# Edge-weighted aggregation of a GNN layer: denominators by TensorE in four column groups, a ring of 16 mask blocks, and a range's closing work placed later

**Profiler page.** The page is one execution under the profiler, slowest core; times in us unless marked ns, Lnnn a source line. Parts: engine busy times, 40 slices in busy tenths (PEclk is TensorE's granted clock), DMA queues, the critical chain, the costliest instruction groups (busy, mean ns, idle before and its releaser), DMA issues. The chain is left out here.

```text
span 5304.0 us, 48231 instructions
## 1 busy us (share of the span) xinstructions
PE 3694.0 (70%) x15080; PEld 1640.7 (31%) x15080; DVE 4034.1 (76%) x6578; ACT 858.6 (16%) x2423; POOL 3212.2 (61%) x3145
## 2 busy tenths in 40 slices
PE   1800246546555517998998599979899798878987
PEld 1300112212221203444443244433334343333433
DVE  4699477666665627888887688879888888879887
ACT  0100010000000006776765100010000100010000
POOL 5200336777777763343333477767777677767777
PEclk9555578778877759999999799989999899989998
DMA  9992364444444419999998444444444444444443
GB/s 368 408 416 108 86 174 163 135 123 140 132 137 129 129 33 200 192 194 191 191 192 166 131 141 141 137 117 148 127 134 135 130 134 128 134 138 136 141 132 99
DMA packets 364045, 846.82 MB, mean 160 GB/s; under 512 B 100487, under 2 KB 178029, under 8 KB 363613
## 3 DMA queue, kind: packets, MB, share of 16 engines
q0 software_dynamic: 140752, 316.84, 27.6%
q1 hardware_dynamic: 173646, 436.97, 23.3%
q10 hardware_dynamic: 49392, 89.94, 5.5%
HBM read 601.13 MB, written 242.36 MB: 159 GB/s over the span
## 5 line engine op out<-in xcount | busy, mean ns | idle before, releaser
L2357 PE MATMUL c_wide<-c_choice,c_parts 128*128 128x512 fp8e4 x8232 | 1878.5, 386 | 289.1 <-DVE c_odd L2442 140.0
L2231 POOL DMA_INDIRECT c_ring<-table,near x1288 | 1293.5, 1004 | 446.0 <-issue 318.2
L2357 PEld LDWEIGHTS c_wide<-c_choice,c_parts 128*128 128x128 bf16 x8232 | 794.4, 99 | 1344.0 <-DVE c_odd L2442 203.4
L2442 DVE TENSOR_TENSOR c_even<-c_even,c_wide 128x1024 f32<-128x1024 f32 x672 | 816.9, 1216 | 6.5 <-DVE c_far L2520 0.9
L2442 DVE TENSOR_TENSOR c_odd<-c_odd,c_wide 128x1024 f32<-128x1024 f32 x644 | 782.9, 1216 | 49.9 <-PE c_wide L2357 47.4
L1514 PE MATMUL a_wide<-a_choice,a_parts 128*128 128x512 fp8e4 (+1 forms) x2058 | 494.6, 391 | 366.7 <-DVE a_hidden L1597 347.4
L1919 PE MATMUL b_agg<-b_mass,b_h_row 128*128 128x512 f32 (+1 forms) x1372 | 591.7, 569 | 162.8 <-DMA b_mass<-masks 162.4
L1880 ACT ACTIVATE b_mass<-b_onehot,mask_r 128x128 f32<-128x128 bf16 x2058 | 625.5, 388 | 259.9 <-DVE b_onehot L1942 259.8
L1393 POOL DMA_INDIRECT a_ring<-table_a,near x430 | 466.6, 1085 | 288.4 <-issue 114.9
L1858 POOL DMA_DIRECT2D b_mass<-masks x343 | 296.6, 865 | 543.3 <-ACT b_mass L1880 525.0
L1400 POOL DMA_INDIRECT masks<-a_value,a_cell x430 | 477.2, 1110 | 131.1 <-issue 130.5
(11 more groups left out here) (337 smaller groups left out, 3163.3 us busy)
## 6 DMA issues: line engine op xcount, KB each, us to landing
c_choice<-chosen SPq DMA_DIRECT2D x196, 896.0 KB
masks<-n_zeros SPq DMA_DIRECT2D x196, 784.0 KB, 7.9
b_mass<-masks POOLq DMA_DIRECT2D x343, 448.0 KB, 7.6
a_pick_row<-picks ACTq DMA_DIRECT2D x343, 256.0 KB
chosen<-a_choice SPq DMA_DIRECT2D x49, 896.0 KB
c_ring<-table,near POOLq DMA_INDIRECT x1288
c_source<-table SPq DMA_DIRECT2D x28, 448.0 KB, 5.6
a_ring<-table_a,near POOLq DMA_INDIRECT x430
```

Of the source, the lines that this page charges most:

```text
L2231: pool.indirect_dma_start(ring[:, at + j, :], None, table1[layer % 2], bass.IndirectOffsetOnAxis(of_u[:, j:j + 1], 0)).then_inc(landed[n % ...
L2357: last = pe.matmul(wide[q][:, lo_c:hi_c], parts[:, s, part, :], choice[e][:, s % CHUNK, lo_c:hi_c], start=(part == 0), stop=(part == 2))
L2442: dve.tensor_tensor(side[:, :], side[:, :], found, ALU.max).then_inc(taken, 1)
```

**Timings so far.**

- Time, median of 3 runs: 5303.2 us (5301.42 to 5311.26)
- Profiled execution, span: 5304.0 us
- Aggregation stage: first to last mask DMA issued by POOL: 2000.9 to 2893.9 us
- Its busy shares, 2005 to 2900 us (895 us): PE 805.42, DVE 728.79, ACT 626.89, POOL 346.92 us
- Mean busy share of the 16 DMA engines there: 0.99
- Granted TensorE clock there, share of 2.4 GHz: 0.94

**Task.**

```
h    = relu(layernorm(x))                                   # 6250 x 128
xc, xn = h[row], h[col]                                     # 200000 edges
mask = sigmoid(relu(xc @ W1[:128] + xn @ W1[128:] + b1) @ W2 + b2)
seg_sum = segment_sum(mask, row)                            # denominator of each node
agg  = segment_sum(mask / (seg_sum[row] + 1e-9) * xn, row)
deg  = segment_sum(1, row)
emb  = where(deg > 0, 0.5*h + 0.5*agg, h)
x    = x + relu(emb @ Wl + bl)
```

**Change tried.**

1. The pile on DVE is gone (L1961, L1964, and with it `AHEAD`): DVE makes blocks and does closing work, and no longer waits for a mask DMA.
2. PE sums all 49 blocks. Four 32-wide column groups (`BANDS`) of the array take one block each: after every fourth block (and after the last, u = 48) `total_bands` issues the column sums of the group, each into 32 partitions of `totals`. The first block of a range uses a 128-wide weight (`ones_first`: ones in 32 columns, zeros in the rest), which starts the accumulation in all partitions.
3. ACT copies the four partial sums to SBUF (`copy_sums`, behind u = 7 of the next range), and PE adds them with a weight that picks one row of each band (`band_heads`) in `total_up`.
4. The ring has 16 blocks. Blocks come free four at a time, by PE alone (`free_by`).
5. Closing work moves: `total_up` stays behind u = 3 on PE, `copy_sums` stands ahead of u = 8 on ACT, `multiply` behind u = 14 on PE, `embed` behind u = 21 and `join` behind u = 34 on DVE, `finish` behind u = 34 on ACT, the row stores on POOL from u = 41. At the start of the stage DVE writes the constant weights (7 memsets).

```diff
-        M_RING = 8
+        M_RING = 16
         SCALED = 6
-        AHEAD = 4
-        FIN_AT = (3, 5, 8, 14)
-        ROWS_AT = 24
+        BANDS, BAND = 4, P // 4
+        SUMS_AT = 8
+        EMBED_AT, JOIN_AT = 21, 34
+        TOTAL_AT, MULTIPLY_AT = 3, 14
+        ROWS_AT = 41
...
+        def free_by(k):
+            return k // TILES * TILES + min(TILES, (k % TILES // BANDS + 1) * BANDS)
...
                 if k >= M_RING:
-                    eng.wait_ge(multiplied, k - M_RING + 1)
-                    if piled_by(k - M_RING):
-                        eng.wait_ge(piled, piled_by(k - M_RING))
+                    eng.wait_ge(multiplied, free_by(k - M_RING))
...
+                def copy_sums(cb):
+                    act.wait_ge(multiplied, (cb + 1) * TILES)
+                    if cb:
+                        act.wait_ge(totals_made, cb)
+                    act.copy(band_sums[:, :], totals[cb % 2][:, 0:RCOLS]).then_inc(sums_copied, 1)
...
                 def total_up(cb):
...
-                    pe.wait_ge(piled, (cb + 1) * len(PILED))
...
+                    pe.wait_ge(sums_copied, cb + 1)
                     for lo_c, hi_c in ((0, BANK), (BANK, RCOLS)):
-                        last = pe.matmul(totals[cb % 2][:, lo_c:hi_c], ones[:, :], pile[cb % 2][:, lo_c:hi_c],
-                                         start=not STRAIGHT, stop=True)
+                        last = pe.matmul(totals[cb % 2][:, lo_c:hi_c], band_heads[:, :], band_sums[:, lo_c:hi_c],
+                                         start=True, stop=True)
...
+                def total_bands(cb, first, count):
+                    for lo_c, hi_c in ((0, BANK), (BANK, RCOLS)):
+                        for u in range(first, first + count):
+                            g, e = u % BANDS, (cb * TILES + u) % M_RING
+                            if u == 0:
+                                last = pe.matmul(totals[cb % 2][:, lo_c:hi_c], ones_first[:, :], flat[e][:, lo_c:hi_c],
+                                                 start=True, stop=False)
+                            else:
+                                last = pe.matmul(totals[cb % 2][g * BAND:(g + 1) * BAND, lo_c:hi_c], ones[:, 0:BAND],
+                                                 flat[e][:, lo_c:hi_c], start=False, stop=(u >= TILES - BANDS),
+                                                 tile_position=(0, g * BAND))
+                            if lo_c:
+                                last.then_inc(multiplied, 1)
...
-                    if u in STRAIGHT:
-                        for lo_c, hi_c in ((0, BANK), (BANK, RCOLS)):
-                            last = pe.matmul(totals[cb % 2][:, lo_c:hi_c], ones[:, :], flat[e][:, lo_c:hi_c],
-                                             start=(u == STRAIGHT[0]), stop=(not PILED and u == TILES - 1))
-                    last.then_inc(multiplied, 1)
+                    if u % BANDS == BANDS - 1 or u == TILES - 1:
+                        first = u // BANDS * BANDS
+                        total_bands(cb, first, u + 1 - first)
...
-                for k in range(BLOCKS + AHEAD):
-                    if k < BLOCKS:
-                        heat(k)
-                        weigh_rest(k)
-                    done = k - AHEAD
...
-                    if u in PILED:
-                        heap(done)
-                    if cb and u == FIN_AT[1]:
+                for k in range(BLOCKS):
+                    cb, u = k // TILES, k % TILES
+                    heat(k)
+                    weigh_rest(k)
+                    if cb and u == EMBED_AT:
                         embed(cb - 1)
-                    if cb and u == FIN_AT[3]:
+                    if cb and u == JOIN_AT:
                         join(cb - 1)
```

More of the change, by code:

```diff
@@ L1734, in gnn @@
         BLOCKS = SELECTS
-        M_RING = 8
+        M_RING = 16
         SCALED = 6
-        AHEAD = 4
-        FIN_AT = (3, 5, 8, 14)
-        ROWS_AT = 24
+        BANDS, BAND = 4, P // 4
[3 more added lines that the diff above has]
+        ROWS_AT = 41
+        FINISH_AT = 41
         ROWS_STORED = 16 * RANGE
[L1741 to L1746, removed]
+        def free_by(k):
+            return k // TILES * TILES + min(TILES, (k % TILES // BANDS + 1) * BANDS)
         with ExitStack() as ctx:
@@ L1755, in gnn @@
             flat = [mass[e][:, :, :].rearrange("p c m -> p (c m)") for e in range(M_RING)]
-            pile = [sb(f"b_pile{e}", [P, RCOLS]) for e in range(2)]
+            band_sums = sb("b_band_sums", [P, RCOLS])
+            ones_first = sb("b_ones_first", [P, P])
+            band_heads = sb("b_band_heads", [P, P])
             h_t = [sb(f"b_h_t{e}", [P, RCOLS]) for e in range(2)]
@@ L1873, in finish @@
                     act.activation(h1[cb % 2][:, :, :], h1[cb % 2][:, :, :], ACT.Relu).then_inc(h1_made, 1)
+                def copy_sums(cb):
[3 more added lines that the diff above has]
+                    act.copy(band_sums[:, :], totals[cb % 2][:, 0:RCOLS]).then_inc(sums_copied, 1)
                 for k in range(BLOCKS):
                     cb, u, e = k // TILES, k % TILES, k % 3
+                    if cb and u == SUMS_AT:
+                        copy_sums(cb - 1)
                     act.wait_ge(hot, k + 1)
@@ L1882, in _ @@
                     last.then_inc(weighed_made, 1)
-                    if cb and u == FIN_AT[3] + AHEAD:
+                    if cb and u == JOIN_AT:
                         finish(cb - 1)
+                copy_sums(RANGES - 1)
                 finish(RANGES - 1)
@@ L1918, in _ @@
                     for lo_c, hi_c in ((0, BANK), (BANK, RCOLS)):
[L1919 to L1926 removed]
+                        pe.matmul(agg[cb % 2][:, lo_c:hi_c], h_row[:, u, :], flat[e][:, lo_c:hi_c],
+                                  start=(u == 0), stop=(u == TILES - 1))
+                    if u % BANDS == BANDS - 1 or u == TILES - 1:
+                        first = u // BANDS * BANDS
+                        total_bands(cb, first, u + 1 - first)
+                    if cb and u == TOTAL_AT:
                         total_up(cb - 1)
[L1928 removed]
+                    if cb and u == MULTIPLY_AT:
                         multiply(cb - 1)
@@ L1953, in weigh_rest @@
                     last.then_inc(rest_weighed, 1)
[L1955 to L1965, removed]
                 def embed(cb):
@@ L2012, in _ @@
                 own.wait()
-                for k in range(BLOCKS + AHEAD):
-                    if k < BLOCKS:
-                        heat(k)
-                        weigh_rest(k)
-                    done = k - AHEAD
-                    if done < 0:
-                        continue
-                    cb, u = done // TILES, done % TILES
-                    if u in PILED:
-                        heap(done)
-                    if cb and u == FIN_AT[1]:
+                dve.memset(ones_first[:, 0:BAND], 1.0).then_inc(bands_set, 1)
+                dve.memset(ones_first[:, BAND:P], 0.0).then_inc(bands_set, 1)
+                heads = Count(dve, bands_set)
+                heads.n = 2
+                heads.did(dve.memset(band_heads[:, :], 0.0))
+                heads.wait()
+                for g in range(BANDS):
+                    heads.did(dve.memset(band_heads[g * BAND:g * BAND + 1, :], 1.0))
+                for k in range(BLOCKS):
[3 more added lines that the diff above has]
+                    if cb and u == EMBED_AT:
                         embed(cb - 1)
-                    if cb and u == FIN_AT[3]:
+                    if cb and u == JOIN_AT:
                         join(cb - 1)
-                    if cb == RANGES - 1 and u == TILES // 2 - 2:
+                    if cb == RANGES - 1 and u == EMBED_AT - 1:
                         wait_stored(dve, last, (RANGES - 1) // 2)
```

10 lines of the change are left out of this document (3 added, 7 removed).

**Predicted.** The DMA engines were taken to bound the aggregation stage. 67 us of emptiness out, less 4 and 1 us at the ends, gives 62 off the profiled 5304.0: 5242 us, range 5215 to 5282.

**Outcome.** The kernel now needs 1.5% less time.

The changed kernel takes 5224.8 us (median of 4 runs, 5217.05 to 5234.23) where the kernel before takes 5303.4: ratio 0.9848, interval 0.9833 to 0.9862, 79 us less. A second series on another chip gave 5215.5 us and 0.984 (0.9823 to 0.9856). The forecast was 5242, 62 us less; the range 5215 to 5282 holds the result. The profiled execution, at 5217, is the fastest of the four, so the 89 us between the two profiled spans are more than the 79 between the medians.

A forecast was written before the change was run, and what follows sets the result against it.

The forecast's parts named there:

- What bounds it: Aggregation stage: the DMA engines set the pace, full at share 1.07, with issue gaps at `embed` (12.57 us) and `join` (6.47).
- (a): Removing DVE's pile: 249 us of adds and copies and 159 us of waits go, which by itself gives nothing.
- (b): PE's sums: four blocks summed in 1.64 us, PE at 103 to 108 us a range beside about 118 of DMA.
- (c): Ring and order of closing work: both holes close; PE is 10 to 17 us late, which does not reach ACT.
- (d): Gain in the stage: the same transfers take 828 instead of 886 us at share 1.07, 67 us of emptiness out.
- (e): Costs at the stage's ends: 4 us behind the last product, 1 us for the memsets before the first block.
- Rival 2: Full is not full: more transfers under way raise the DMA rate, PE becomes the bound, 5156 us; chance 0.03.
- Rival 3: PE's column groups do not overlap, a group costs 6.0 instead of 1.64 us, 5509 us; chance 0.05, milder form included.
- Rival 4: Nothing changes: PE, not DMA, sets the pace, time within 0.2% of 5303 us; chance 0.05.

The follow-up runs named there:

- The ring alone: The kernel before with a ring of 16 instead of 8 and nothing else: 5300.0 us, ratio 0.9996.
- the longer lead with the pile kept: The kernel before with a ring of 16, `AHEAD` 12 instead of 4 and `ROWS_AT` 28 instead of 24: 5214.1 us, ratio 0.9836.

**Why the prediction was right, and where it was off.**

- *What bounds it.* Right for the kernel before: the DMA set the pace, and the two holes a range came from `embed` and `join`. The ring alone, which changes nothing, and the longer lead with the pile kept, which closes the holes, show it.
- *(a) The pile gives nothing by itself.* Right, and shown: keeping it costs nothing once the lead is there.
- *(b) PE's sums.* Right: 1.64 us a group. The drain of which the Trainium skill speaks ("TensorEngine Tiling (Array Packing)", "Key Properties") shows in no row beyond that and the 0.2 us named next. PE's range was estimated at 103 to 108 us; it is 112.8 busy and 2.2 waiting. What was missing is the lower clock behind `multiply` (3.35 us for a block of 1.67, and 0.4 on the group behind it) and 0.2 us at each group's return to full width (6.22 us for four products, not 6.0). With that PE has no room left beside a DMA of 115 us a range. The share of weight loads, by which the prediction gave PE room, does not tell the two kernels apart: 388 of 895 us before, 339 of 806 now.
- *(c) The order.* `embed`'s hole closed as worked out: block 22 was issued with three or four transfers not yet landed. PE came 12 to 14 us late out of `multiply` and reached 15 to 17 us (10 to 17 forecast), and was still 1 to 3 us late at a range's end, so that it never waited for a mask DMA in ranges 1 to 6; the prediction had it wait at most blocks. `join` was misjudged: block 35 was to be 10 us ahead of its turn, but in range 1 ACT had waited 4.01 and 0.72 us for buffers in the groups before, and block 35 landed 3.2 to 6.0 us behind its predecessor in the six ranges, 1 to 4 late. SP's loads fell into that gap, so the share did not drop (1.08 to 1.11 in the six gaps) and it cost next to nothing. They had filled much of `join`'s hole before, too; that they would cover a late block now was not worked out.
- *(d) The gain: the term that was mis-sized.* I took out 67 us of emptiness and let the same transfers take 828 us at the share 1.07. Summed from the packets, over 16 engines, they took 886.9 us before (2005 to 2900) and 860.9 now (2012 to 2818). These 26, or 24 us of stage at 1.07, are the missing part; 67 + 24 = 91, and 91.4 were measured from first to last product (894.9 and 803.5). Most of the 26 are slow packets, 23.2 us of excess before and 3.3 after. The assumption that failed is that the two steady stretches of the earlier trace rows show the transfers' own pace everywhere. A window of the trace of before that I had not weighed shows otherwise:

```profile
2284.00:2304.00 20.00, 20.00 (x50) 10.88 (x49) 17.93 (x37) 13.90 (x45) 6.82 (x8) 0.76 1.04 191
```

  Behind the hole the engines are busy at 1.04 and move 191 GB/s instead of 210. And the split into emptiness and packets holds only as bookkeeping. Without holes but with a shallow queue the stage is 65 us longer than that of the changed kernel (930.3), with a deep queue but holes 81 us (946.7); the two add up to more than the whole gain of 88. What closing the holes alone would bring at the depth of before no run shows.
- *(e) The ends.* 3.0 us behind the last product, 1.4 us of memsets ahead of the first block: 4.4 against 5.
- *The number.* The mechanism was right as far as the holes go, and the packets' part was missing. That the time still fell into the range has some luck in it: the second series, 5215.5, lies at the range's lower edge.
- *Rival 2* was rejected too fast. The rate of the best stretches did not rise, 210 to 211 GB/s, which was the argument against it; but a deeper queue did raise the mean rate, from 194 to 215 GB/s over the stage, by closing the holes and by removing slow packets.
- *Rival 3* had the right price: 5505 measured for sums one behind the other, 5509 forecast. *Rival 4* is refuted for the kernel before: the longer lead with the pile kept leaves PE its work and gains 88 us. But PE was nearer to the bound than the prediction thought, and the change brought it level with the DMA.

**What to carry to other kernels.**

Before taking work off an engine that waits for a DMA in its own order, move the wait: a longer distance between producing and consuming, with buffers to match, gave the whole gain here with three numbers changed, while the buffers alone gave none. When the lead grows, move work that depends on a later engine back with it: `embed` at its old place gave nearly all of the gain away. Where a DMA stream is the bound, read the rate beside the busy share in several stretches, and keep more than three transfers under way.

**What the runs showed of the hardware.**

- Accumulating DMAs of 448 KB (128 rows of 3584 bytes): with at most three under way 1865 of 43,904 packets took over 450 ns, and a steady stretch moved 195 GB/s; with at most six 130 packets and 211 GB/s; without a limit 124 and 139 packets, and 210 to 211 GB/s. The kernel before, with three to four, had 910. Limits of four and five were not tried, nor plain DMAs.
- Sixteen f32 records in four 32-wide column groups take 1.64 us, 16 of full width 6.02 us.
- Seven 128-column f32 matmuls behind a wait of 2.2 us, with seven one-row bias matmuls between them: the granted clock was at its lower level for 10 to 14 us in each of six ranges. Without the bias matmuls it was down for 3.4 us in two or three of the six (window means 0.94 to 0.96 and 0.99 to 1.00). Both together were worth some 10 us a range, about 4 for the bias matmuls and 6 for the clock by the estimate above.
